# A graph network in five passes: the work between the passes rearranged

## The diff under test

- The part of the gates that comes from the nodes (x @ w_hh) is computed in the last five groups of pass 1 and kept in memory of the core; it was added in PSUM after the pass.
- W2 and w_ih are multiplied once at the start, so that the gates come straight from the sums; the separate message projection goes.
- After pass 1, sums, gates, norms and relation tables run batch by batch; the norm of the first 15 node tiles is finished while the rest is in the gates, and the first relation tiles are started from it.
- The relation table is stored by node (row = node * 8 + relation): 2 KB in one piece per partition; three buffers of their own instead of four.
- The norm before pass 1 runs in three parts, the clearing of xg is moved to GpSimd, that of a row of xT to the start. The last norm runs in five parts.
- The tables of the groups of passes 3 and 4 are computed with groups spread over partitions and laid out by a matmul, before pass 1; they were computed on every partition alike, before pass 2.

```diff
+GATES_BESIDE = [2, 2, 2, 3, 4]
+GATE_UNITS = -(-NT // 2)
+FIRST_NORM = 3
+THIRDS = [slice(0, 10), slice(10, 20), slice(20, NT)]
...
 # TensorE, once
+            tr(banks(6)[0:D, 0:D + 1], w2b_t[:, :], ident[0:D + 1, 0:D + 1]).then_inc(s_wqT[0], 1)
+            mm(banks(5)[0:D + 1, 0:3 * D], wqT[:, 2, :], wi_t[0:D, :], start=True, stop=True).then_inc(s_fold[0], 1)
...
 # TensorE, pass 1
+            def gates_of_nodes(u):
+                if u >= 2:
+                    pe.wait_ge(s_gh[1], u - 1)
+                for t in range(2 * u, min(2 * u + 2, NT)):
+                    last = mm(banks(4 + u % 2)[:, t % 2 * 3 * D:(t % 2 + 1) * 3 * D], xT[:, tile(t)], wh_t[:, :],
+                              start=True, stop=True)
+                last.then_inc(s_gh[0], 1)
...
                 if at(-1):
                     message_sums(at(-1))
+                    for u in gates_beside(at(-1)):
+                        gates_of_nodes(u)
...
 # TensorE, after pass 1
-            transposes(lambda t: OUT[:, t * NV:t * NV + D + 1], D + 1, *s_aT)
-            pe.wait_ge(s_aT[1], 5)
-            project(w2b_t[:, :], qT, D + 1, D, *s_mT)
-            pe.wait_ge(s_mT[1], 5)
-                    mm(o[:, 0:3 * D], mT[:, tile(5 * b + j)], wi_t[:, :], start=True, stop=False, skip_group_check=True)
-                    mm(o[:, 0:2 * D], xT[:, tile(5 * b + j)], wh_t[:, 0:2 * D], start=False, stop=True, skip_group_check=True)
-                    last = mm(o[:, 3 * D:4 * D], xT[:, tile(5 * b + j)], wh_t[:, 2 * D:3 * D], start=True, stop=True, skip_group_check=True)
+            def gates_of_sums(b):
+                pe.wait_ge(s_aT[1], b + 1)
+                if b >= 1:
+                    pe.wait_ge(s_cand, b)
+                for j in range(5):
+                    last = mm(gate_sums(j), qT[:, tile(5 * b + j)], wg_t[:, :], start=True, stop=True)
+                last.then_inc(s_gate[0], 1)
+            def turn_nodes(b):
+                pe.wait_ge(s_batch, len(THIRDS) + (1 if b < FIRST_NORM else 2))
...
+            def relations(b):
+                pe.wait_ge(s_xT[1][1], s_xT[1][2] + b + 1)
+                for t in range(5 * b, 5 * b + 5):
+                    if t >= 3:
+                        pe.wait_ge(s_xw[1], t - 2)
+                    mm(banks(5 + t % 3), xT[0:D, tile(t)], rel_t[:, :], start=True, stop=True).then_inc(s_xw[0], 1)
+            turn_sums(0)
+            for b in range(5):
+                if b + 1 < 5:
+                    turn_sums(b + 1)
+                gates_of_sums(b)
+            for b in range(5):
+                turn_nodes(b)
+                relations(b)
...
 # SyncE
-            xwv = t_rel.rearrange("(r t p) f -> t p r f", r=RELS, p=P)
+            xwv = t_rel.rearrange("(t p r) f -> t p (r f)", r=RELS, p=P)
...
 # ScalarE, after pass 1
+            copy_sums(0)
             for b in range(5):
+                if b + 1 < 5:
+                    copy_sums(b + 1)
+                sigmoids(b)
+                if b == FIRST_NORM:
+                    deviations(slice(0, 5 * b))
+                if b == 4:
+                    keep_relations(range(0, 2))
+                tangents(b)
+                if b == 3:
+                    copy_nodes(0)
+            keep_relations(range(2, 5))
+            deviations(slice(5 * FIRST_NORM, NT))
+            for b in range(1, 5):
+                copy_nodes(b)
+                keep_relations(range(5 * b, 5 * b + 5))
...
 # VectorE, before pass 1
-            V.memset(xg[:, :, :, :], 0.0)
-            link(V.memset(xT[D:D + 1, :], 1.0))
-            V.memset(xg[:, :, :, XW_ - 1:XW_], 1.0)
-            link(V.tensor_tensor(Wk[:, :, :], outv[:, :, 0:D], per_node(stat[:, 1, :]), ALU.mult))
-            link(V.tensor_tensor(Wk[:, :, :], Wk[:, :, :], X[:, :, :], ALU.add))
-            layer_norm()
+            for t in THIRDS:
+                link(V.tensor_tensor(Wk[:, t, :], outv[:, t, 0:D], per_node(stat[:, 1, t]), ALU.mult))
+                link(V.tensor_tensor(Wk[:, t, :], Wk[:, t, :], X[:, t, :], ALU.add))
+                layer_norm(t)
+            nodes_done()
...
             clear(q1, False)
+            V.memset(outv[:, :, D + 1:NV], 1.0)
+            group_tables()
             split_nodes(Bt, D, s_A[1], 5)
...
 # VectorE, after pass 1
+            for b in range(5):
+                add_gates(b)
+                if b >= 1:
+                    last = centre(batches(b - 1, b))
+                    if b == FIRST_NORM:
+                        last.then_inc(s_var, 1)
+                candidates(b)
+                if b == FIRST_NORM:
+                    scale(batches(0, b))
+                blend(b)
+            centre(batches(4, 5)).then_inc(s_var, 1)
+            scale(batches(FIRST_NORM, 5))
...
 # VectorE, group_tables: NG = 226 groups, GC = 2
-                c3 = cmp.rearrange("p (g v) -> p g v", v=NT - 1)
-                link(V.tensor_tensor(c3, srt[:, 4, 1:NT].unsqueeze(1).broadcast_to([P, NG, NT - 1]),
-                                     gnum[:, :].unsqueeze(2).broadcast_to([P, NG, NT - 1]), ALU.is_le))
+                c3 = group_cmp.rearrange("p (c v) -> p c v", v=NT - 1)
+                link(V.tensor_tensor(c3, srt[:, 4, 1:NT].unsqueeze(1).broadcast_to([P, GC, NT - 1]),
+                                     group_num.unsqueeze(2).broadcast_to([P, GC, NT - 1]), ALU.is_le))
...
+                dve.wait_ge(s_tile[1], 2)
+                bucket_f, base_f = (banks(0)[:, c * P:c * P + NG] for c in (0, GC))
```

More of the change, by code:

```diff
@@ L137, in gnn_kernel @@
         wh_t = sb("wh_t", [D + 1, 3 * D])
+        wg_t = sb("wg_t", [NV, 3 * D])
         rel_t = sb("rel_t", [D, RELS * D])
@@ L274, in bank_h, with relation_rows, gate_sums, gates_beside @@
             return banks(b).bitcast(bf16)
+        def relation_rows(t):
+            return tables[:, t % 3 * 512:(t % 3 + 1) * 512]
+        def gate_sums(j):
+            return banks(2 + j // 2)[:, j % 2 * 3 * D:(j % 2 + 1) * 3 * D]
+        def gates_beside(g):
+            first = g.k - (TILE_GROUPS - len(GATES_BESIDE)) if g.static else -1
+            if first < 0:
+                return range(0)
+            before = sum(GATES_BESIDE[:first])
+            return range(before, before + GATES_BESIDE[first])
         s_const = sem("constants_ready")
@@ L386, in gnn_kernel @@
         s_aT = pair("sums_transposed")
-        s_mT = pair("messages")
-        s_gate = pair("gates")
+        s_gh = pair("gates_of_nodes")
+        s_gate = sem("gates_of_sums_on_pe"), sem("gate_inputs_ready")
+        s_sig = sem("gates_ready")
         s_cand = sem("candidate_input_ready")
@@ L391, in gnn_kernel @@
         s_xw = pair("relation_tables")
-        s_xwo = [sem(f"relation_table_stored{i}") for i in range(4)]
+        s_xwo = [sem(f"relation_table_stored{i}") for i in range(3)]
         s_wqT = pair("query_weights_transposed")
@@ L510, in done @@
             e.wait_ge(s.sem, s.base + s.n * s.per)
-        wqT = rows[0:D, :, :].rearrange("p t f -> p (t f)")[:, 0:2 * (D + 1)].rearrange("p (i f) -> p i f", i=2)
-        WEIGHTS = [(w1s_t, w1s), (w1d_t, w1d), *((w1e_t[i * FE:(i + 1) * FE, :], w1e) for i in range(3)), (w2b_t, w2b), (wi_t, wi), (wh_t, wh), (rel_t, xw_w)]
+        wqT = rows[0:D, :, :].rearrange("p t f -> p (t f)")[:, 0:3 * (D + 1)].rearrange("p (i f) -> p i f", i=3)
+        WEIGHTS = [(w1s_t, w1s), (w1d_t, w1d), *((w1e_t[i * FE:(i + 1) * FE, :], w1e) for i in range(3)), (w2b_t, w2b), (wi_t, wi), (wh_t, wh), (wg_t[D + 1:NV, :], wi[D:D + 1, :]), (rel_t, xw_w)]
         for i in range(2):
@@ L675, in load_rows_or_table @@
                 if g.static and g.k == SLOTS4 - 1:
[L676 to L677 removed]
+                    for t, n in ((slice(0, 20), 4), (slice(20, NT), 5)):
+                        sp.wait_ge(s_A[1], n)
+                        sp.dma_start(t_a.rearrange("(t p) f -> p t f", p=P)[:, t, :], Wk[:, t, :]).then_inc(passes[1].start, 16)
             sweep(sp, q1.n, lambda at: at(0) and load_rows_or_table(at(0)))
[L681 removed]
+            xwv = t_rel.rearrange("(t p r) f -> t p (r f)", r=RELS, p=P)
             for t in range(NT):
                 sp.wait_ge(s_xw[1], t + 1)
[L684 to L687, removed]
+                sp.dma_start(xwv[t, :, :], relation_rows(t)).then_inc(s_xwo[t % 3], 16)
+            for j in range(3):
+                sp.wait_ge(s_xwo[j], 16 * len(range(j, NT, 3)))
             sp.sem_inc(passes[2].start, 16 * NT)
@@ L724, in _, with third_of, transposes @@
             last.then_inc(s_cells, 1)
-            def transposes(source, width, on_pe, copied, base=0):
+            def third_of(b):
+                pe.wait_ge(s_batch, b // 2 + 1)
+            def transposes(source, width, on_pe, copied, base=0, ready=None):
                 for b in range(5):
+                    if ready:
+                        ready(b)
                     if b >= 2:
@@ L887, in _ @@
             cell_sweep(pe, step, lambda r, c: None, CELL_ROUNDS)
-            pe.wait_ge(s_X, 2)
```

(129 more changed lines are left out.)

98 lines of the change are left out of this document (52 added, 46 removed).

## The program it belongs to

```python
x = layernorm(x + L0(x, src, dst))                  # cosine attention
# L1: edge network, sums, gated update
h = relu(concat(x[src], x[dst], edge_features) @ W1.T + b1)
agg = segment_sum(h @ W2.T + b2, dst)
gi = agg @ w_ih.T + b_ih
gh = x @ w_hh.T + b_hh
r = sigmoid(i_r + h_r); z = sigmoid(i_z + h_z); n = tanh(i_n + r * h_n)
x = layernorm(x + (1 - z) * n + z * x)
# L2: eight relations
XW = einsum('nf,rfo->rno', x, W)
x = layernorm(x + segment_sum(XW[etype, src] * A[:, None], dst))
x = layernorm(x + L3(x, src, dst, edge_weight1))    # two attention convolutions
```

## The kernel as it stood

| | us |
|---|---|
| median of three (lowest, highest) | 6437.42 (6435.28, 6444.66) |
| profiled execution | 6450.91, span 6449.1 |
| PE busy | 4399.2 (68%) |
| DVE busy | 4215.2 (65%) |
| POOL busy | 4178.6 (65%) |
| ACT busy | 2652.1 (41%) |
| mean granted TensorE clock | 0.537 of full |

### Profiler output for the unedited kernel

One profiled execution on the slowest core, in us unless ns is written; L12 is line 12 of the kernel. 1 busy time (PEld: TensorE's weight loads), 2 busy tenths in 40 slices (PEclk: granted clock), 3 DMA queues, 4 the chain that ended last, 5 costly groups with the idle time before them and its releaser, 6 DMA issues.

```text
span 6449.1 us, 156680 instructions
## 1 busy us (share of the span) xinstructions
PE 4399.2 (68%) x34824; PEld 3745.4 (58%) x34843; DVE 4215.2 (65%) x13054; ACT 2652.1 (41%) x9049; POOL 4178.6 (65%) x4298
## 2 busy tenths in 40 slices
PE   2444677777866666665333333788888878888887
PEld 2223666667755555554333333677777767777776
DVE  7998566665566666655444333777777757777776
ACT  1323677777633333333111111444444434444443
POOL 0543677775057777763777777677777747777774
PEclk9776555555555555555555555555555555555555
DMA  3443344443312222222111112111111131111113
GB/s 122 114 117 88 99 106 108 109 108 104 97 36 41 41 40 41 40 32 53 26 26 26 26 26 26 27 26 26 26 26 26 26 22 26 26 26 26 26 26 22
DMA packets 618303, 328.89 MB, mean 51 GB/s; under 512 B 247912, under 2 KB 555168, under 8 KB 618203
## 3 DMA queue, kind: packets, MB, share of 16 engines
q1 hardware_dynamic: 481178, 198.31, 11.8%
q0 software_dynamic: 137024, 129.39, 11.8%
HBM read 245.12 MB, written 82.18 MB: 51 GB/s over the span
## 4 chain that ended last, share of the span: by engine, by line
POOL 24%; issue 23%; PE 16%; SPq 14%; DVE 12%; DMA 9%; ACT 1%; DVEq 1%; POOLq 0%; ACTq 0%
POOL xg L565 24%; SPq L642 10%; DMA xg<-conv_nodes,gidx 7%; PE PS L768 5%; PE PS L759 3%; SPq L636 2%; DVE qT_all L1483 2%; DVE qT_all L1484 2%; PE PS L979 2%; PE PS L749 1%; PE PS L791 1%; DMA xg<-relation_nodes,gidx 1%; PE PS L777 1%; SPq L602 1%; DVE big L1448 1%
## 5 line engine op out<-in xcount | busy, mean ns | idle before, releaser
L565 POOL DMA_INDIRECT xg<-conv_nodes,gidx x1808 | 1715.0, 949 | 650.7 <-issue 458.6
L548 POOL DMA_INDIRECT edges_by_destination<-row,slot_i x810 | 863.1, 1066 | 699.7 <-ACT slot_i L1046 473.3
L565 POOL DMA_INDIRECT xg<-source_part,gidx x832 | 807.4, 970 | 496.2 <-issue 252.4
L565 POOL DMA_INDIRECT xg<-relation_nodes,gidx x832 | 787.0, 946 | 365.6 <-issue 243.0
L876 PE MATMUL PS<-qT_all,xg 128*128 x3024 | 736.7, 425 | 303.4 <-DVE xg L1699 300.0
L876 PEld LDWEIGHTS PS<-qT_all,xg 128*128 128x128 f32 x3024 | 681.5, 331 | 358.2 <-issue 357.7
L768 PE MATMUL PS<-xg,sort_b 128*128 128x66 f32 x3616 | 879.3, 425 | 3.5 <-DVE sort_b L1874 3.5
L1792 DVE TENSOR_TENSOR OUT<-OUT,PS 128x65 f32 (+1 forms) x1664 | 370.1, 222 | 748.6 <-PE PS L979 532.8
L979 PE MATMUL PS<-xg,sort_b 128*128 128x64 f32 x1664 | 408.6, 427 | 646.7 <-DMA xg<-relation_nodes,gidx 384.0
L768 PEld LDWEIGHTS PS<-xg,sort_b 128*128 128x128 f32 x3616 | 812.4, 330 | 43.5 <-issue 30.4
L979 PEld LDWEIGHTS PS<-xg,sort_b 128*128 128x128 f32 x1664 | 370.5, 328 | 686.2 <-issue 644.2
(11 more groups left out here) (343 smaller groups left out, 8892.6 us busy)
## 6 DMA issues: line engine op xcount, KB each, us to landing
big<-edges_by_source SPq DMA_DIRECT2D x1512, 64.0 KB
edges_by_source<-sort_a SPq DMA_DIRECT2D x125, 320.0 KB, 2.9
xg<-conv_nodes,gidx POOLq DMA_INDIRECT x1808
edges_by_destination<-feat SPq DMA_DIRECT2D x1, 15688.0 KB, 44.5
rows<-edges_by_destination SPq DMA_DIRECT2D x208, 74.0 KB
xg<-source_part,gidx POOLq DMA_INDIRECT x832
xg<-relation_nodes,gidx POOLq DMA_INDIRECT x832
edges_by_destination<-row,slot_i POOLq DMA_INDIRECT x810
```

The lines of the kernel that those rows point to most:

```text
L548: pool.indirect_dma_start(out=t_edge1[:, :], in_=row1[:, j, c * RF:(c + 1) * RF], in_offset=None, out_offset=bass.IndirectOffsetOnAxis(ap= ...
L565: pool.indirect_dma_start(out=xg[:, g.ring, j, cols], out_offset=None, in_=table[:, :], in_offset=bass.IndirectOffsetOnAxis(ap=gidx[:, g.r ...
```

## Measured

The edit hardly moved the run time (+0.16%).

Over 18 executions of each the changed kernel took 6450.77 us (6435.48 to 6457.45) and the kernel before 6438.52 us (6431.83 to 6457.07). The ratio is 1.0016, interval 1.0008 to 1.0023: slower by about 10 us, where 14 us less was forecast (6423 for 6437 us).

A forecast was written before the change was run, and what follows sets the result against it. The passes were taken as bounded by GpSimd's gathers or by attention, nearly unchanged. Terms -4 +5 -8 -6 = -13 us, and about 1 us more from the last norm, gave 6423 us, range 6408 to 6436.

The forecast's parts named there:

- the last norm in batches: Norm after pass 4, done in five parts: about 1 us won.
- The first gap: GpSimd's wait from 1771 to about 1819 us, before pass 1: a shorter VectorE chain and earlier transposes win 4 us.
- the group tables: Tables for passes 3 and 4, moved before pass 1: their 27 us already lay beside the stores, so worth nothing.
- The drain: End of pass 1: 25 gate matmuls, 19 us of TensorE work in a stretch with gaps, 5 us lost.
- The gate stretch: Gates after pass 1: first batch reaches ScalarE about 11 us sooner, period grows to about 8.3 us, net about 8 us won.
- The relation stretch: Nodes to first gather of pass 2, 40 us: five tiles made earlier, larger stores, one buffer fewer, 6 us won.
- the strongest way to the other side: TensorE never regains full clock making relation tiles, having no rest before: 46 us there, drain costs 10, total 6440 us.
- the second gap: GpSimd's wait from 2873 to 2985 us, between passes 1 and 2: about 8 us won in gates, 6 in relation tables.

## Afterwards

### Why the prediction was wrong

**The loss is the last norm.** The prediction gave the last norm in batches a gain of about 1 us, with no working behind it. It costs 13 us: after pass 4 the kernel takes 53.6 us instead of 40.5. With only the last norm put back whole, the changed kernel runs at 0.9994 of the kernel before (0.9985 to 1.0003), and the kernel before with nothing but that norm in parts runs at 1.0016 (1.0007 to 1.0025), as much as the whole change. The step that failed is that the order of ScalarE's stream was not read. In the changed kernel the five square roots stand on ScalarE in a loop behind the loop of five copies, while VectorE waits for each root before the next batch. VectorE stood idle for 15.59 us and then had four batches of 3.89 us left with no partner. With each root put behind the copy of its batch, still in parts, the stretch after pass 4 takes 39.8 us.

The Trainium skill says on the page Perfetto Trace Analysis, under "Tensor Engine Instruction (MATMUL, LD_WEIGHTS)", that ScalarE, VectorE and GpSimd are strict first-in first-out queues. The trace agrees: the root whose input was ready at 6405.62 us ran at 6420.96, after the last copy at 6419.22 and a table load of 1.28 us.

**The rest of the change won about 4 us instead of 13.** That is what the kernel with the last norm put back shows (10 us less to 2 us more than the kernel before). Part of it may come from a place for which the prediction had no term: the first stage was shorter by about 9 us or more in all seven profiles with the changed code than in the two with the old, and the cause is open. The terms that it did have came out as follows.

**The first gap gave nothing instead of 4 us.** The shorter chain was real: the gathers of pass 1 begin 37.4 us after the first stage, before 42.0 (at 1812.3 us, and not at about 1819, as the prediction read it). But the gathers run ahead by four groups, and the prediction treated their start as the start of the pass. Work starts when VectorE has split the node table, and that came only 0.7 us earlier. TensorE's projections now ran wholly at the clock 0.50 (10.92 us for 50 matmuls, before 9.28 us), and the group tables' matmul of 2.07 us stands among them. GpSimd then waited 3.67 us for indices, and the last gather of pass 1 came at 1101.7 us after the first stage, before at 1101.8. Four more profiles with this code have 1103.3 to 1106.6 us and one more with the old has 1098.6, so the term may even be a loss of some us.

**The drain cost 3.5 us, for 5 forecast.** It is 18.3 us for 14.8 from the last gather of pass 1 to the turning of the sums. With the gates of the nodes moved to the start of pass 1 the gap between the passes was 3.4 us shorter, which confirms that price.

**The gate stretch won 7 us or nothing, for 8 forecast.** From the turning of the sums to the last nodes it took 51.1 us, for 58.2 in the profile of the kernel before. The steps behind the term were right: the first gate batch reached ScalarE 7.5 us after the turning began, before 18.4, and the period was 8.04 us for 8.3 forecast. But the price of the old code isn't fixed: in its second profile, that of the kernel before with the last norm in parts, the same stretch took 51.0 us, with the clock at 1.00 for longer, while the changed code ran at 0.50 from end to end. That the term was met is thus in part luck of the profile it was read from.

**The relation stretch lost 4 us instead of winning 6.** The prediction counted on TensorE's full clock there for most of the tiles, and named the opposite as the strongest way to the other side, 46 us. It took 44.5 us, before 40.2, with the clock at 0.50 from end to end. So that figure was nearly met, but its stated reason, the missing rest, is wrong: with all tiles made after 10.87 us of idle TensorE the clock was still 0.50 and the stretch 57.9 us. With that same idle time, but all 25 node tiles turned back to back before the relation tiles, the clock rose while they were turned and was 1.00 for the next 22 us, a tile took 0.88 us and the stretch 31.1 us. That kernel, with the last norm whole, ran at 0.9962 of the kernel before (0.9948 to 0.9976). So the batch-wise turning used up all that the better stores could give: about 17 us of the gap (114.0 us against 97.3).

The Trainium skill, on the page TensorE: Matmul & The Clock Gate, says under "Loop structure matters more than you think" that the loop nest determines whether matmuls keep the fast clock, and puts back-to-back matmuls first. The trace agrees that the order matters: up to the first gather of pass 2 the kernel with all relation tiles late and the one with all nodes turned at once differ only in the order of TensorE's and ScalarE's work in this stretch and in a second pair of banks for the turning. Back-to-back matmuls alone were not enough here: in the first gap of the changed kernel TensorE was busy for 20.95 of 21.0 us, behind tiles turned in runs of ten, ten and five, and the clock stayed at 0.50.

The prediction priced the group tables at nothing when they left the second gap. Their 27 us on VectorE lay beside the stores, and the gap didn't get shorter, which fits; no run moved them alone.

Together: the forecast was -4 +5 -8 -6 -1. This pair of profiles gives 0 for the first gap, +0.8 for the second (+3.5 -7.0 +4.3) and +13.1 for the last norm, 14 us, beside a difference of medians of 12 us. That the two agree so well is in part chance, as the sum leaves out the shorter first stage, and against the second profile of the old code the second gap lost 7.7 us. What stands on its own is the price of the last norm, measured in both directions.

### What to carry to other kernels

When a step is cut into parts, follow the parts through the instruction order of every engine that takes part: a part that stands behind the last copy of another engine's stream is not pipelined, and its consumer stops at the first. A producer that runs ahead by a ring gains nothing from an earlier start unless the consumer also starts earlier. Where TensorE has tiles to turn after a pause, try it with all of them in one run, and look at the granted clock before cutting the turning into batches to overlap a tail. Read the price of a stretch from more than one profile where its clock changes.

### What the runs showed of the hardware

The granted clock depended on how work resumed after a pause. After the same 10.87 us of idle TensorE, 25 transposes in one run of 4.93 us were followed by clock 1.00 for 22 us; five transposes, a pause of 0.79 us, ten matmuls of 8.9 us and a turn, repeated, stood at 0.50 for 55 us, 50.6 of them busy. Each side was profiled in one execution of one kernel, and the low clock once more in a second kernel with this order (late tiles and the gates of the nodes at the start of pass 1). The same was seen elsewhere in the changed kernel: its tail keeps the turning of 25 tiles in two close runs, and there the clock rises. Windows of the kernel after, in the tail:

```profile
6392.80:6397.00 4.20, 4.02 (x20) 2.99 (x20) 0.00 (x0) 2.11 (x4) 0.00 (x0) 0.59 0.00 0
6397.00:6400.00 3.00, 2.17 (x17) 1.91 (x17) 0.00 (x0) 1.30 (x2) 0.00 (x0) 0.95 0.00 0
6400.00:6410.00 10.00, 10.00 (x48) 10.00 (x49) 2.79 (x7) 0.87 (x2) 0.00 (x0) 0.50 0.01 2
```

It fell again after a few us there, and stayed at 1.00 for 22 us in the relation stretch; how long it is held differs and was not studied. In the two profiles that share the old code of the gap between passes 1 and 2, its length was 113.2 and 106.3 us, the second with the clock at 1.00 through most of the gates. In three profiles of the changed code, at 0.50 throughout, it was 114.0, 114.0 and 114.1 us. So a single profile of a stretch in which the clock changes is uncertain by some 7 us.
